# The mixture bias of a fused GNN and FFN kernel, moved into the expert stream as one fp16 product

**Profiler page.** The page is one execution under the profiler, slowest core; times in us unless marked ns, Lnnn a source line. Parts: engine busy times, 40 slices in busy tenths (PEclk is TensorE's granted clock), DMA queues, the critical chain, the costliest instruction groups (busy, mean ns, idle before and its releaser), DMA issues.

```text
span 1956.1 us, 40676 instructions
## 1 busy us (share of the span) xinstructions
PE 1607.2 (82%) x13504; PEld 1190.2 (61%) x13504; DVE 1447.3 (74%) x4436; ACT 1059.1 (54%) x3028; POOL 421.2 (22%) x312
## 2 busy tenths in 40 slices
PE   4988989889899830177998998899899889988987
PEld 3777777777777720155665566566556656665653
DVE  3788888888888768547668767867776776677676
ACT  3777777777776620055455445545544654555450
POOL 1111111111111010223222321322232232223210
PEclk9999999999999965589999999999999999999998
DMA  2121212212111140101101100110111011011000
GB/s 71 55 70 54 75 59 64 70 54 75 59 57 62 39 154 1 48 25 33 44 5 43 38 29 19 38 43 5 43 38 32 17 38 43 5 43 38 22 6 16
DMA packets 85508, 84.56 MB, mean 43 GB/s; under 512 B 6528, under 2 KB 84360, under 8 KB 85208
## 3 DMA queue, kind: packets, MB, share of 16 engines
q1 hardware_dynamic: 85176, 83.22, 13.3%
q0 software_dynamic: 288, 0.79, 0.1%
HBM read 58.26 MB, written 25.72 MB: 43 GB/s over the span
## 4 chain that ended last, share of the span: by engine, by line
PE 42%; DVE 35%; issue 12%; ACT 8%; DVEq 1%; POOL 1%; DMA 1%; POOLq 0%; SPq 0%; ACTq 0%
PE work L812 8%; PE big L979 7%; PE big L812 6%; PE big L842 5%; DVE probs L1507 4%; DVE masked L1248 4%; DVE probsT_lo L1211 3%; PE work L867 3%; DVE acc L1537 3%; DVE hpre L1624 2%; DVE z L1206 2%; DVE stats L1196 2%; PE turn L855 2%; ACT probsT_hi L620 2%; PE big L1077 2%
## 5 line engine op out<-in xcount | busy, mean ns | idle before, releaser
L1537 DVE SCALAR_TENSOR_TENSOR acc<-big,coef_low,acc 128x256 f32<-128x256 f32 x512 | 246.9, 482 | 115.3 <-PE big L979 104.5
L630 ACT ACTIVATE probs<-masked,negmax 128x256 f32<-128x256 f32 x512 | 253.7, 510 | 10.1 <-DVE negmax L1248 9.7
L1248 DVE CUSTOM_DVE_ANT_0 masked<-big,mask_nm 128x256 f32<-128x256 f32 x512 | 186.6, 421 | 83.4 <-PE big L842 78.3
L812 PE MATMUL work<-xl,probsT 128*128 128x128 f32 (+1 forms) x1280 | 190.3, 303 | 2.4 <-ACT probsT L756 1.7
L812 PEld LDWEIGHTS work<-xl,probsT 128*128 128x128 f32 x1280 | 174.0, 196 | 17.4 <-ACT probsT L756 4.1
L588 POOL TENSOR_TENSOR wide_masked<-wide,mask_ds 128x1024 f32<-128x1024 f32 x64 | 150.0, 2356 | 157.2 <-DVE negmax L1507 126.4
L611 ACT ACTIVATE probs<-probs,negmax 128x256 f32<-128x256 f32 x320 | 158.9, 499 | 33.8 <-DVE negmax L1507 33.3
L1211 DVE SCALAR_TENSOR_TENSOR probsT_lo<-turn,probsT_hi 128x512 f16<-128x512 f32 x256 | 164.4, 683 | 12.8 <-ACT probsT_hi L620 12.4
L506 POOL TENSOR_TENSOR rstd<-var,minus_half 128x2 f32<-128x2 f32 x64 | 45.2, 706 | 582.9 <-DVE var L1202 582.8
L1507 DVE CUSTOM_DVE_ANT_0 probs<-wide_masked,relu 128x256 f32<-128x256 f32 x320 | 140.3, 489 | 40.1 <-ACT relu L686 35.4
L979 PE MATMUL big<-ew_hi,z_hi 128*128 128x512 f16 x512 | 153.2, 381 | 15.7 <-DVE acc L1537 13.6
(11 more groups left out here) (246 smaller groups left out, 3658.6 us busy)
## 6 DMA issues: line engine op xcount, KB each, us to landing
x_in<-in_x_dram SPq DMA_DIRECT2D x32, 256.0 KB, 2.7
adj_in<-in_adj_dram SPq DMA_DIRECT2D x32, 256.0 KB, 2.9
x_keep<-in_x_dram SPq DMA_DIRECT2D x32, 256.0 KB, 2.7
x_dram<-x SPq DMA_DIRECT2D x32, 256.0 KB, 2.2
z_dram<-z SPq DMA_DIRECT2D x32, 256.0 KB, 2.2
z<-z_dram SPq DMA_DIRECT2D x32, 256.0 KB, 4.1
adj_in<-in_adj_t_dram SPq DMA_DIRECT2D x32, 256.0 KB, 4.3
x_keep<-x_dram SPq DMA_DIRECT2D x32, 256.0 KB, 2.9
```

The costliest lines, as they stand in the source:

```text
L630: ins = nc.scalar.activation(probs[u % 2][:, k, :], masked[u % 2][:, k, :], ACT.Exp, bias=negmax[g][:, u, k:k + 1], scale=-1.0, accum_out= ...
L812: ins = nc.tensor.matmul(dst, lhs(c), rhs(c), start=(c == 0), stop=(c == chunks - 1))
L1248: ins = nc.vector.tensor_tensor_reduce(masked[u % 2][:, k, :], big4(0 if u == 0 else 1)[:, k, :], mask_nm[g][:, k % 2, :], -1.0, -2 * MASK ...
L1537: ins = nc.vector.scalar_tensor_tensor(out=acc[g][:, t, :], in0=bank[m % 2][:, b * D:b * D + D], scalar=coef_low[g][:, t, 2 * two + b:2 * ...
```

**Timings so far.**

- time, median of 3 runs (lowest to highest): 1966.09 us (1959.52 to 1966.38)
- profiled execution, its time and its span: 1957.87 us, 1956.1 us
- TensorE matmul (PE) busy: 1607.2 us, 82%
- VectorE (DVE) busy: 1447.3 us, 74%
- ScalarE (ACT) busy: 1059.1 us, 54%
- chain that ended last, by engine: PE 42%, DVE 35%, issue 12%, ACT 8%
- bias product, L1077, 128 fp32 matmuls: 379 ns each (median)
- coefT copy, L738, 32 times: 373 ns each (median)

**Computes.**

```python
x = x + gnn0(layernorm(x), adj)                  # attention, 8 heads
x = x + routed_ffn(layernorm(x))                 # Sinkhorn routing
x = x + gat(adj, layernorm(x))                   # two graph attention layers, 4 heads and 1 head
z = layernorm(x)
coeffs = softmax(z @ mixer_w.T + mixer_b)        # [tokens, 8]
y = einsum('bsk,bsko->bso', coeffs, einsum('bsi,koi->bsko', z, expert_weights))
x = x + y + einsum('bsk,ko->bso', coeffs, expert_biases)
```

**Modification.** The bias product becomes one fp16 product: rows 0, 32, 64 and 96 of a 128-row stack hold the high and low fp16 parts of the biases, and the same rows of the transposed coefficients hold their high part (twice) and their low part (twice), so that the four products of parts are summed over the rows. The coefficient transposes of both graphs form one unit (`TURN`) after expert unit 2, and the two bias products are units after 5 and 13. VectorE adds each bias product to `acc` with its scale when it comes to it, and `acc` starts from x2 in the first unit. ScalarE copies the transposed coefficients once, after the first group of relu.

```diff
-        coefT = pair("coefT", [P, NT, P])
+        coefT = sb("coefT", [P, 2, NT, P], F16)
+        coef_full = pair("coef_full", [P, NT, EM])
+        coef_hi = pair("coef_hi", [P, NT, EM], F16)
...
-        coef_turned, coefT_ready, mixb_made, acc_ready = (events2(s) for s in (
-            "coef_turned", "coefT_ready", "mixb_made", "acc_ready"))
-        experts_made, experts_used = event("experts_made", 16), event("experts_used", 16)
+        coef_turned, coefT_ready = event("coef_turned"), event("coefT_ready")
+        experts_made, experts_used = event("experts_made", 18), event("experts_used", 18)
+        TURN, BIAS0, BIAS1 = "turn", 16, 17
+        units = [0, 1, 2, TURN, 3, 4, 5, BIAS0, *range(6, 14), BIAS1, 14, 15]
+        summed = [m for m in units if m is not TURN]
+
+        def used_after(m):
+
+            return summed.index(m) + 1
...
-            sp.dma_start(eb_sb[0:EM, :], expert_b).then_inc(weights2_in, 16)
+            for a in range(4):
+                sp.dma_start(eb_sb[32 * a:32 * a + EM, :], expert_b).then_inc(weights2_in, 16)
...
-                if e is not None:
-                    for g in range(2):
-                        act.wait_ge(coef_turned[g].sem, coef_turned[g].now(e))
-                        nc.scalar.copy(coefT[g][:, :, :], bank[g][:, 0:2 * P].rearrange("p (t n) -> p t n", t=NT))\
-                            .then_inc(coefT_ready[g].sem, 1)
+                def keep_coefs():
+                    act.wait_ge(coef_turned.sem, coef_turned.now(e))
+                    nc.scalar.copy(coefT[:, :, :, :],
+                                   bank[units.index(TURN) % 2].rearrange("p (g t n) -> p g t n", g=2, t=NT))\
+                        .then_inc(coefT_ready.sem, 1)
+
                 if s is None:
+                    keep_coefs()
                     return
                 act.wait_ge(cols_kept[0].sem, cols_kept[0].now(s))
                 relu_part(s, 0, 0)
+                if e is not None:
+                    keep_coefs()
                 for j in range(6):
...
-            def experts(e, m):
+            def expert_unit(e, at):
+                m, to = units[at], bank[at % 2]
+                if at < 2:
+                    pe.wait_ge(shifted[at].sem, shifted[at].now(e))
+                elif units[at - 2] is TURN:
+                    pe.wait_ge(coefT_ready.sem, coefT_ready.now(e))
+                else:
+                    pe.wait_ge(experts_used.sem, experts_used.now(e, used_after(units[at - 2])))
+                if m is TURN:
+                    for g in range(2):
+                        pe.wait_ge(coef_ready[g].sem, coef_ready[g].now(e))
+                    for g in range(2):
+                        for t in range(NT):
+                            ins = nc.tensor.transpose(to[:, (g * NT + t) * P:(g * NT + t) * P + P], coef[g][:, t, :],
+                                                      ident[:, :])
+                    ins.then_inc(coef_turned.sem, 1)
+                    return
+                if m >= BIAS0:
+                    pe.wait_ge(coefT_ready.sem, coefT_ready.now(e))
+                    for t in range(NT):
+                        ins = nc.tensor.matmul(to[:, t * D:t * D + D], coefT[:, m - BIAS0, t, :], eb_parts[:, :],
+                                               start=True, stop=True)
+                    ins.then_inc(experts_made.sem, 1)
+                    return
                 g, t, two = m // 8, m % 8 // 4, m % 4
-                if m < 2:
-                    pe.wait_ge(acc_ready[m].sem, acc_ready[m].now(e))
-                if m >= 2:
-                    pe.wait_ge(experts_used.sem, experts_used.now(e, m - 1))
                 n = 0
...
-                        ins = nc.tensor.matmul(bank[m % 2][:, :], zt[g][:, c, t * P:t * P + P],
+                        ins = nc.tensor.matmul(to, zt[g][:, c, t * P:t * P + P],
                                                w[:, c, two * 2 * D:two * 2 * D + 2 * D], start=(n == 0), stop=(n == 5))
...
-                    for _ in range(n):
-                        if e is not None:
-                            experts(e, unit[0])
-                            unit[0] += 1
+                    if e is None:
+                        return
+                    while n or unit[0] < len(units) and units[unit[0]] in (TURN, BIAS0, BIAS1):
+                        n -= units[unit[0]] not in (TURN, BIAS0, BIAS1)
+                        expert_unit(e, unit[0])
+                        unit[0] += 1
 
...
                     w1_product(1, 1)
-                if e is not None:
-                    for g in range(2):
-                        pe.wait_ge(coef_ready[g].sem, coef_ready[g].now(e))
-                        for t in range(NT):
-                            ins = nc.tensor.transpose(bank[g][:, t * P:t * P + P], coef[g][:, t, :], ident[:, :])
-                        ins.then_inc(coef_turned[g].sem, 1)
-                if e is not None:
-                    for g in range(2):
-                        pe.wait_ge(coefT_ready[g].sem, coefT_ready[g].now(e))
-                        for t in range(NT):
-                            ins = nc.tensor.matmul(bank2(g)[:, t, :], coefT[g][:, t, :], eb_sb[:, :],
-                                                   start=True, stop=True)
-                        ins.then_inc(mixb_made[g].sem, 1)
                 if s is None:
...
+                setup(nc.vector.tensor_scalar(eb_parts[:, :], eb_sb[:, :], SPLIT, None, ALU.mult))
+                for at in (32, 96):
+                    setup(nc.vector.scalar_tensor_tensor(out=eb_parts[at:at + 32, :], in0=eb_sb[at:at + 32, :],
+                                                         scalar=SPLIT, in1=eb_parts[at:at + 32, :], op0=ALU.mult,
+                                                         op1=ALU.subtract))
...
-                    for _ in range(n):
-                        if e is None:
-                            return
-                        m = unit[0]
+                    if e is None:
+                        return
+                    while n or unit[0] < len(summed) and summed[unit[0]] >= BIAS0:
+                        m = summed[unit[0]]
                         unit[0] += 1
+                        if unit[0] > 1:
+                            v.wait_ge(experts_used.sem, experts_used.now(e, unit[0] - 1))
+                        v.wait_ge(experts_made.sem, experts_made.now(e, unit[0]))
+                        made = bank[units.index(m) % 2]
+                        if m >= BIAS0:
+                            g = m - BIAS0
+                            nc.vector.scalar_tensor_tensor(
+                                out=acc[g][:, :, :], in0=made.rearrange("p (t n) -> p t n", n=D),
+                                scalar=1 / (SPLIT * PROB_SPLIT), in1=acc[g][:, :, :], op0=ALU.mult, op1=ALU.add)\
+                                .then_inc(experts_used.sem, 1)
+                            continue
+                        n -= 1
                         g, t, two = m // 8, m % 8 // 4, m % 4
-                        if m % 8:
-                            v.wait_ge(experts_used.sem, experts_used.now(e, m))
-                        v.wait_ge(experts_made.sem, experts_made.now(e, m + 1))
+                        if m % 8 == 0:
+                            v.wait_ge(out_stored[g].sem, out_stored[g].before(e))
                         for b in range(2):
                             ins = nc.vector.scalar_tensor_tensor(
-                                out=acc[g][:, t, :], in0=bank[m % 2][:, b * D:b * D + D],
-                                scalar=coef_low[g][:, t, 2 * two + b:2 * two + b + 1], in1=acc[g][:, t, :],
-                                op0=ALU.mult, op1=ALU.add)
+                                out=acc[g][:, t, :], in0=made[:, b * D:b * D + D],
+                                scalar=coef_low[g][:, t, 2 * two + b:2 * two + b + 1],
+                                in1=(x2 if two == 0 and b == 0 else acc)[g][:, t, :], op0=ALU.mult, op1=ALU.add)
...
-                        nc.vector.tensor_tensor(coef[g][:, :, 0:EM], mix[g][:, :, :],
-                                                mixs[g][:, :].unsqueeze(2).broadcast_to([P, NT, EM]), ALU.mult)\
-                            .then_inc(coef_ready[g].sem, 1)
+                        prep(nc.vector.tensor_tensor(coef_full[g][:, :, :], mix[g][:, :, :],
+                                                     mixs[g][:, :].unsqueeze(2).broadcast_to([P, NT, EM]), ALU.mult))
+                        prep(nc.vector.tensor_scalar(coef_hi[g][:, :, :], coef_full[g][:, :, :], PROB_SPLIT, None,
+                                                     ALU.mult))
+                        for a in range(2):
+                            nc.vector.tensor_copy(coef[g][:, :, 32 * a:32 * a + EM], coef_hi[g][:, :, :])
+                        for a in range(2, 4):
+                            ins = nc.vector.scalar_tensor_tensor(
```

(28 more changed lines are left out.)

**Outcome.** Slower: a run takes 5.1% more time than it did.

The changed kernel takes 2062.89 us (median of 4 runs, 2057.58 to 2067.02), against 1962.8 us of the kernel before, measured beside it (1958.8 to 1966.38). The ratio is 1.0509, with a 95% interval of 1.0473 to 1.0545: 100 us slower, far outside the range forecast.

The account below looks back on a forecast made before the run. The prediction took the chain of waits at the head of 15 steps as the bound: 1.2 + 0.75 + 0.5 = 2.45 us a step, about 37 us in all, less some for slack, giving 1993 us, range 1958 to 2012.

Parts of the forecast that it names:

- the places: Head of each of the 15 expert-stream steps, then VectorE before the next hpre and at a late unit's bank.
- the main term: Head of each step: ScalarE's exponentials start 2.5 us later, so hpre comes some 1.2 us later.
- the expected gain: Head of each step: the row maximum starts about 2.8 us earlier; if only VectorE's start counts, 23 us less, 1943 us.
- the first term of the sum: From the step's head to hpre: TensorE's aggregation ends near 1466.7, so hpre comes some 1.2 us later.
- the sum: Over each step: 1.2 + 0.75 + 0.5 = 2.45 us, times 15 about 37 us.
- The bias passes: VectorE, two extra passes of about 0.7 us: 0.75 us before the next hpre, 0.5 us at a late unit's bank.
- The discount: Over all 15 steps: some of the about 37 us taken off for slack not seen, giving 1993 us.
- the three delays that the prediction named: In each step: hpre 1.2 us later, 0.75 us before the next hpre, 0.5 us at a late unit's bank.

**Why the prediction was wrong.**

The prediction said slower, 1993 us, with a range of 1958 to 2012; measured were 2062.89 us, 100 us above the kernel before. The direction and the places were right, and the size of the main term was not. Below, places in a step count from the second exponential of the mixer's softmax, and hpre is VectorE's result from the attention's first aggregation. Unless a mean is given, the steps compared are those that begin at 1449.24 before and at 1427.59 after.

**The main cause.** ScalarE's program has the copy of the transposed coefficients between the two relu groups of the attention. The transposes stand behind expert unit 2 on TensorE, unit 2 needs the bank that VectorE frees when it has used unit 0, and VectorE does that only after the first row maximum. So ScalarE stands still for 7.24 us (6.29 to 7.25 us over the steps), with the second relu group and the exponentials behind it. With that one copy moved behind the first exponentials, and all else as changed, the kernel took 1975.83 us: 87 of the 100 us came back. With the transposes put ahead of unit 0 instead, it took 1978.92 us. A part of these 87 us is the lower clock of the matmuls that follow the idle times, told below. The Trainium skill's page "TensorE: Matmul & The Clock Gate", in its section "Architectural detail: the array is 16× 32×32, not 1× 128×128", says that ScalarE and VectorE keep strictly to the order of their queues. The trace agrees: the second relu group ran at 1437.60, right behind the copy, while with the copy moved both groups ran without a break, in 3.29 us.

**Where the expected gain went.** The prediction had the row maximum 2.8 us earlier than before, since the fp32 bias product and the adds had left the head of the step. That happened against the step that it had read: 3.45 us into the step instead of 6.13. Against a step at the full clock, with the row maximum at 4.58 us, only 1.13 us were won. And VectorE then ran out of work for 4.94 us, because the next row maximum needs the second relu group.

**The step that failed: the first term of the sum, by which hpre "comes some 1.2 us later".** It came 4.73 us later in the step (21.00 us against 16.27). The sum priced expert unit 2 at the 1.29 us that a unit takes at the full clock. But TensorE stood idle for 4.41 us ahead of unit 2, and what followed ran at a granted clock of 0.50: unit 2 took 2.74 us, and the coefficient transposes 0.87 us on the chain, where the sum had about 0.7. After a second idle time of 4.24 us, behind ScalarE's late exponentials, the transposes of the softmax weights took 1.97 us and units 3 and 4 3.47 us. With both idle times filled by matmuls without use, all waits kept, the kernel took 2015.51 us, 47 us less, and hpre lay 17.56 us into the step, 1.29 us later than before: the 1.2 us of the prediction, at the clock that it had assumed. The prediction gave no working for the way from the exponentials to hpre; its result held at the full clock alone, and against a step that itself had the dip. The Trainium skill's page "TensorE: Matmul & The Clock Gate", Part 1, section "What's actually happening", describes the gate that lets an idle array run at 1.2 GHz instead of 2.4. The trace agrees: 2.74 us against 1.29 for the six matmuls of an expert unit.

**The bias passes.** 0.75 us were forecast for the first pass on VectorE, ahead of the second hpre, and 0.5 us for the second, late in the step. Between the first and the second hpre the loss grew from 4.73 to 5.55 us (28.07 against 22.52), so by 0.82, and by the step's end to 6.21, so by another 0.66. Both terms were about right as delays. With both bias products and their passes left out, the changed kernel gives back 12 us, less than these sums, because the first hpre then comes 0.57 us later on average; with the copy moved as well, about 18 us (1.0069 to 0.9978 of the time before).

**The step that was read.** The prediction took one step of the kernel before for all. It was one of those with the dip of the clock: 69.00 us, in which the bias product takes 3.52 us of the chain. The step ahead of it ran at the full clock: the bias product took 1.99 us, hpre came at 14.72 us, and the step took 67.46 us. Six of the 15 steps had the dip at their head. Against the steps without it the new waits cost hpre 2.84 us even at the full clock (17.56 against 14.72), and not 1.2. Over 13 steps the mean is 68.31 us before ((1792.51 - 904.44) / 13) and 75.06 us after ((1878.29 - 902.50) / 13), 6.75 us a step, so the true loss is larger than the 6.21 us that the step compared shows.

**The discount.** The sum came to 37 us and was cut to about 27 "for slack that I can't see". There was no such slack: with the idle times filled a step took 71.80 us on average, 2.80 more than the step that was read, against the 2.45 us of the sum. So the 6.75 us lost a step fall into 3.26 us of the clock, which the fill gave back (75.06 less 71.80), 2.80 us of the three delays that the prediction named, and 0.69 us by which the step read was longer than the mean.

What stays open: the granted clock also dips at the head of 6 steps of the kernel before, and not of the others. What decides that wasn't tried, nor was why hpre comes later once the bias products are left out.

**What to carry to other kernels.**

Moving work into another engine's stream moves the waits with it: ask for each instruction that another engine must now run in between what it waits for, and whether what stands behind it in that engine's program could have run. When a change opens an idle time on TensorE, price what follows it at the lower clock too, and read more than one step before a sum is multiplied by the number of steps.

**What was not expected of the hardware.**

34 matmuls without use in each of 15 steps, 7.67 us of TensorE's time (4.05 and 3.62), made the kernel 47 us faster, because what followed them ran at a granted clock of 1.00 instead of 0.50. With ScalarE's copy moved, the idle time ahead of unit 2 was still 4.41 us, the second one was gone, and filling the first gave 9 us.
